# The row bias of attention scores: a product per unit, or the bias operand of the exponential

## The chip, the cores and the metric

The kernel runs on one core of one Trainium2 chip. The metric is the device time of one execution in microseconds (us). TensorE is called PE (its weight loads PEld), VectorE DVE, ScalarE ACT, GpSimd POOL and SyncE SP, as in the profile.

## The reference

One block on 16 sequences of 64 tokens with 512 features: cross-attention to a context of 512 rows per sequence, a selective scan (16 states), and a mixture of 16 experts of which each token takes 4. The change touches the attention alone:

```python
def proj(x, W, b):
    y = jnp.einsum('btd,ed->bte', x, W) + b
    return y.reshape(B, -1, H, DK).transpose(0, 2, 1, 3)
q = proj(Q, Wq, bq)
k = proj(K, Wk, bk)
v = proj(V, Wv, bv)
scores = jnp.einsum('bhqd,bhkd->bhqk', q, k) / jnp.sqrt(jnp.float32(DK))
attn = jax.nn.softmax(scores, axis=-1)
out = jnp.einsum('bhqk,bhkd->bhqd', attn, v)
...
x = x + _L0_xattn_ref(_layernorm(x, axis=-1), ctx_1024, ctx_1024, ...)
x = x + _L0_attn_ref(_layernorm(x, axis=-1), ...)
x = x + _L0_ffn_ref(_layernorm(x, axis=-1), ...)
```

With H = 16 and DK = 64 on rows of 512 features, the reshape folds two tokens into one set of 16 heads: the even tokens' 8 heads see the even context rows, the odd tokens' 8 heads the odd ones. The key bias bk enters a score as q·bk, one number per query row, the same for every key.

## The kernel before, in words

Everything is f32. The 16 sequences form 4 groups of 4. A group's attention has 8 units: one sequence and one parity, with 8 heads x 32 tokens = 256 query rows (two blocks of 128, `QB = 2`) against 256 keys. `UNIT0[g] + k` is the number n of unit k in group g, 0 to 31.

The program is written engine by engine; each engine runs its own list in order and waits on semaphores. PE's list for a group is `attention(g)` (lines 667 to 696). It begins with `attn_prep(g)` (593): the query projection, the products q·bk (606, eight rows by token), and the queries carried into the context's space (626), which ACT copies to `queries_ctx` (887). DVE's `key_bias(g)` (1170) spreads q·bk into `sb8`, eight rows of which each is zero except in its own head's columns, and raises `qbk_ready`. Then come the units:

- `scores(g, k)` (632): per query block four accumulating products over the 512 features (640) and a fifth (641), the bias product, with `sb8` as weights of 8 rows by 128 columns and a row of ones broadcast over 256 keys as what is moved. It raises `scores_full` (`s_full`).
- DVE's `neg_max(n)` (1180) takes the negative maximum per row from the bank. ACT's `exps(n)` (895) applies the exponential with it as bias operand and sums the rows; DVE's `invert_sums(n)` (1227) inverts the sums, and ACT's `normalise(n)` (905) applies them.
- `probs_t(n)` (645) transposes the probabilities, ACT's `copy_probs(n)` (918) copies them, and `weighted_ctx(n)` (655, products at 663) multiplies them with the context; ACT's `keep_ctx` (912) copies that.

PE's order interleaves the units: scores of k+1, weighted context of k-1, transposes of k. The scores use two banks in turn, and so do the transposes; banks 6 and 7 are handed out in turn by `job_a`, and the list `a_jobs()` (121) holds the same sequence for the counts that SP and DVE wait for.

SP loads the context of each unit twice, transposed (`load_ctx_t`, 365, two units ahead) and as rows (`load_ctx_n`, 372), and in the same list the broadcasts of the scan's B and C (`load_bc`, 395). POOL clears the memory of the experts' inputs with 40 transfers, about 1 MB each, five per unit from the end of unit 7's scores to the end of unit 14's (1520 to 1526); they wait for `s_full`.

During the attention of groups 1 to 3, DVE also runs the scan of the group before. Its 16 states (`scan_step`, 1232) each take four passes over 128x2048: u times B (1241), the scan (1244), times C (1247), and the sum (1251). One state falls to each attention unit, and the unit's `neg_max` and `invert_sums` stand on DVE before and after the scan instruction (lines 1442 to 1454). ACT computes the state's decay (998) between the unit's exponentials and copies. Group 0's attention has no scan beside it. After the attention of a group follow projections, a convolution and the inputs of its scan; after group 3, the last scan and the experts (62 blocks).

On DVE, `step` makes each operation wait for the one before; `neg_max` had no such step.

## Time and profile before

| | us |
|---|---|
| median of 3 runs | 1388.53 |
| the runs | 1385.58, 1388.53, 1398.92 |
| the profiled execution | 1391.52 |
| its span, first to last instruction | 1389.8 |

The stages in the span: attention of group 0 from about 35 to 115 us; of group 1 from 217 to 370; of group 2 from 474 to 600; of group 3 from 714 to 840; the experts from about 957 us. PE's granted clock averages 0.876 of full speed. Numbers in the rows of the trace are start and length in us; "x8" counts instructions; what stands in square brackets is the idle time before the first of them and what ended it.

### The profile page before, as it was taken

To read this page: it belongs to the slowest core of one execution; us is meant where nothing else is said; L and a number is where in the kernel's file an instruction comes from. 1 tells how busy PE (TensorE), PEld (TensorE's weight loads), DVE (VectorE), ACT (ScalarE), POOL (GpSimd) and SP (SyncE) were. 2 spreads that over 40 slices of the span, in tenths; PEclk is the share of its full clock that TensorE was granted. 3 is DMA by queue.
4 is the path that set the end of the run, shared out by engine and by line. 5 is a ranking of instruction groups with operands and counts; after the bars stand their busy time and mean duration, and the time that the engine had idled before them with its cause. 6 is when DMAs were issued, how large, how long until landed. Compare 5 with 4: busy or idle time off the path is not lost.

```text
span 1389.8 us, 12665 instructions
## 1 busy us (share of the span) xinstructions
PE 1067.9 (77%) x3996; PEld 693.3 (50%) x3996; DVE 990.1 (71%) x934; ACT 610.4 (44%) x1350; POOL 126.6 (9%) x113
## 2 busy tenths in 40 slices
PE   6996754866597569769657776935999999989993
PEld 4774633645374346547435554632445454545451
DVE  1201399877989999997899998885999994313312
ACT  4442564434275545526645553632554532223221
POOL 0010002211000023000003300012000000223102
PEclk9998987777798788779978978956999999999997
DMA  7346005999310044330004414018899994999994
GB/s 269 106 147 262 17 16 195 403 396 346 136 36 8 17 128 146 97 139 14 15 18 128 151 38 145 8 40 291 317 355 366 356 363 144 367 342 406 409 402 122
DMA packets 114033, 266.15 MB, mean 192 GB/s; under 512 B 10160, under 2 KB 43056, under 8 KB 113968
## 3 DMA queue, kind: packets, MB, share of 16 engines
q1 hardware_dynamic: 98096, 207.16, 42.8%
q0 software_dynamic: 15872, 58.20, 10.8%
q8 instruction: 32, 0.52, 0.2%
q14 instruction: 33, 0.27, 0.1%
HBM read 197.03 MB, written 68.29 MB: 191 GB/s over the span
## 4 chain that ended last, share of the span: by engine, by line
DVE 43%; PE 37%; DMA 9%; ACT 6%; issue 3%; POOL 1%; SPq 0%; POOLq 0%; DVEq 0%; ACTq 0%
DVE state L1244 14%; PE bank L745 10%; DVE state L1241 7%; DVE y_acc L1251 7%; PE bank L713 7%; DVE state L1247 6%; PE bank L766 5%; PE bank L640 4%; DMA ctx<-in_ctx_t 4%; PE bank L663 3%; DMA queries_ctx<-in_dt_t 2%; ACT decay L998 2%; PE bank L735 1%; DMA bc_bcast<-bc_scratch 1%; PE bank L641 1%
## 5 line engine op out<-in xcount | busy, mean ns | idle before, releaser
L1244 DVE TENSOR_TENSOR_SCAN state<-decay,state 128x2048 f32<-128x2048 f32 x64 | 282.9, 4420 | 13.2 <-ACT decay L998 12.2
L745 PE MATMUL bank<-expert_w,block_x_t 128*128 128x512 f32 x496 | 228.6, 604 | 10.0 <-ACT block_x_t L1048 10.0
L640 PE MATMUL bank<-ctx,queries_ctx 128*128 128x256 f32 x512 | 153.9, 453 | 43.2 <-ACT queries_ctx L887 22.8
L640 PEld LDWEIGHTS bank<-ctx,queries_ctx 128*128 128x128 f32 x512 | 110.3, 227 | 76.7 <-ACT queries_ctx L887 25.0
L1251 DVE TENSOR_TENSOR y_acc<-y_acc,state 128x2048 f32<-128x2048 f32 x64 | 146.6, 2291 | 1.9
L663 PE MATMUL bank<-probs,ctx 128*128 128x256 f32 x512 | 133.5, 419 | 18.2 <-ACT probs L922 13.8
L1247 DVE TENSOR_TENSOR state<-state,bc_bcast 128x2048 f32<-128x2048 f32 x64 | 146.1, 2283 | 1.1
L745 PEld LDWEIGHTS bank<-expert_w,block_x_t 128*128 128x128 f32 x496 | 91.8, 195 | 103.9 <-issue 91.8
L998 ACT ACTIVATE decay<-delta_odd,params 128x256 f32<-128x256 f32 x256 | 106.3, 497 | 80.9 <-DVE state L1244 71.3
L1534 POOL DMA_INDIRECT dispatched<-ffn_x,slot x32 | 65.6, 2050 | 814.7 <-DVE slot L1333 806.2
L998 ACT ACTIVATE decay<-delta_even,params 128x256 f32<-128x256 f32 x256 | 107.0, 499 | 71.6 <-DVE state L1244 63.0
L1388 DVE SCALAR_TENSOR_TENSOR hidden<-hidden,bank 128x256 f32<-128x256 f32 x62 | 26.1, 421 | 147.4 <-ACT hidden L1052 135.7
L663 PEld LDWEIGHTS bank<-probs,ctx 128*128 128x128 f32 x512 | 104.8, 210 | 44.4 <-ACT probs L922 15.9
L766 PE MATMUL bank<-expert_w,hidden_t 128*128 128x512 f32 x248 | 117.0, 594 | 2.9 <-ACT hidden_t L1062 2.9
L713 PE MATMUL bank<-normed_t,queries_ctx 128*128 128x256 f32 x512 | 114.8, 387 | 4.8 <-DMA queries_ctx<-in_dt_t 3.6
L713 PEld LDWEIGHTS bank<-normed_t,queries_ctx 128*128 128x128 f32 x512 | 98.5, 194 | 22.8 <-DMA queries_ctx<-in_dt_t 6.3
L1241 DVE TENSOR_TENSOR state<-u_even,bc_bcast 128x2048 f32<-128x2048 f32 x32 | 73.3, 2292 | 20.6 <-DMA bc_bcast<-bc_scratch 19.5
L1052 ACT ACTIVATE hidden<-bank 128x256 f32<-128x256 f32 x62 | 23.6, 380 | 139.3 <-PE bank L745 134.5
L766 PEld LDWEIGHTS bank<-expert_w,hidden_t 128*128 128x128 f32 x248 | 46.8, 190 | 61.1 <-issue 57.4
L915 ACT ACTIVATE queries_ctx<-bank 128x512 f32<-128x512 f32 x64 | 36.2, 587 | 87.9 <-PE bank L663 87.9
L1241 DVE TENSOR_TENSOR state<-u_odd,bc_bcast 128x2048 f32<-128x2048 f32 x32 | 73.3, 2290 | 1.2 <-DMA bc_bcast<-bc_scratch 0.2
L1058 ACT ACTIVATE block_y<-bank 128x512 f32<-128x512 f32 x62 | 36.9, 595 | 72.1 <-PE bank L766 69.5
(184 smaller groups left out, 1284.9 us busy)
## 6 DMA issues: line engine op xcount, KB each, us to landing
dispatched<-ffn_x POOLq DMA_DIRECT2D x38, 1024.0 KB, 16.7
expert_w<-in_eg_t SPq DMA_DIRECT2D x62, 512.0 KB
expert_w<-in_eu_t SPq DMA_DIRECT2D x62, 512.0 KB
expert_w<-in_ed_t SPq DMA_DIRECT2D x62, 512.0 KB
ctx<-in_ctx_t SPq DMA_DIRECT2D x32, 512.0 KB, 7.1
ctx<-in_ctx_n SPq DMA_DIRECT2D x32, 512.0 KB, 4.1
bc_bcast<-bc_scratch SPq DMA_DIRECT2D x64, 256.0 KB, 5.3
block_x<-dispatched SPq DMA_DIRECT2D x62, 256.0 KB
```

Source lines behind the costliest of these rows:

```text
L640: pe.matmul(o, QT[g][:, k, c, qb * P:(qb + 1) * P], ctxT[n % 2][:, c, :], start=(c == 0), stop=False)
L663: mm = pe.matmul(b[:, cc * Q:(cc + 1) * Q], ctxN[n % 2][:, j, c * P:(c + 1) * P], probT[n % 2][:, j, :], start=(j == 0), stop=(j == KC - 1))
L713: mm = pe.matmul(b[:, kk * gt:(kk + 1) * gt], w[:, c, (k + kk) * P:(k + kk + 1) * P], xT[g][:, c, :], start=(c == 0), stop=(c == DC - 1))
L745: mm = pe.matmul(o, xbT[q % 2][:, c, :], w_gu[q % NW][:, :, c, :], start=(c == 0), stop=(c == DC - 1))
L766: mm = pe.matmul(bank[4 + q % 2][:, :], hidT[q % 2][:, c, :], w_dn[q % NW][:, c, :], start=(c == 0), stop=(c == IC - 1))
L998: ins = act.activation(dA[n % 2][:, k * gt:(k + 1) * gt], dlt[g][:, k, :], ACT.Exp, scale=par[:, c:c + 1])
L1058: act.activation(yb[q % NX], bank[4 + q % 2][:, :], ACT.Copy).then_inc(y_rdy, 1)
L1241: step(dve.tensor_tensor(h3, u[g], bs, ALU.mult))
L1244: dve.tensor_tensor_scan(h, dA[n % 2][:, 0:sw], h, 0.0, ALU.mult, ALU.add).then_inc(scan_rd, 1)
L1247: step(dve.tensor_tensor(h3, h3, cs, ALU.mult))
L1251: dve.tensor_tensor(acc_[:, 0:sw], acc_[:, 0:sw], h, ALU.add).then_inc(step_done, 1)
L1534: pool.indirect_dma_start(xd[WAVE_OF[c]], bass.IndirectOffsetOnAxis(slot[:, i:i + 1].bitcast(U32), 0), fx[:, t, :], None).then_inc(dispatc ...
```

## The change

The bias product leaves `scores`. Once per group, after `attn_prep`, PE computes q·bk for every query row: sixteen products (8 units x 2 blocks) with the same 8x128 weights from `sb8`, each moving one column of ones into one column of a bank. ACT copies these 16 columns to `row_bias` and raises `row_bias_ready`. `neg_max` first takes the negative maximum of the scores without bias, then subtracts the unit's two bias columns and adds them again, each step waiting for the one before; the exponential takes the result as its bias operand. Since the bias is one number per row, it falls out of the softmax.

```diff
@@ a_jobs
+        out += [("row_bias", g)]
         for k in range(NUS[g] + 1):
@@ attn_prep, PE
                 pe.wait_ge(sb8_rdy, g + 1)
+                b = job_a()
+                for k in range(NUS[g]):
+                    for qb in range(QB):
+                        mm = pe.matmul(b[:, k * QB + qb:k * QB + qb + 1], sb8[g][:, k, qb * 4:(qb + 1) * 4, :], ones8[0:H, :],
+                                       start=True, stop=True)
+                mm.then_inc(a_full, 1)
@@ scores, PE
                     for c in range(DC):
-                        pe.matmul(o, QT[g][:, k, c, qb * P:(qb + 1) * P], ctxT[n % 2][:, c, :], start=(c == 0), stop=False)
-                    mm = pe.matmul(o, sb8[g][:, k, qb * 4:(qb + 1) * 4, :], ones8[0:H, :].to_broadcast([H, KEYS]),
-                                   start=False, stop=True)
+                        mm = pe.matmul(o, QT[g][:, k, c, qb * P:(qb + 1) * P], ctxT[n % 2][:, c, :],
+                                       start=(c == 0), stop=(c == DC - 1))
@@ attn_prep, ACT
+                b = job_a()
+                act.activation(rowb[g][:, 0:NUS[g] * QB], b[:, 0:NUS[g] * QB], ACT.Copy).then_inc(a_free, 1)
+                act.wait_ge(a_free, ja.n)
+                act.nop().then_inc(rowb_rdy, 1)
@@ neg_max, DVE
-            def neg_max(n):
+            def neg_max(g, k):
+                n = UNIT0[g] + k
+                nm = nmax[:, n % 2 * QB:(n % 2 + 1) * QB]
+                add = rowb[g][:, k * QB:(k + 1) * QB]
                 dve.wait_ge(s_full, n + 1)
-                dve.tensor_reduce(nmax[:, n % 2 * QB:(n % 2 + 1) * QB],
-                                  bank[n % 2][:, :].rearrange("p (b k) -> p b k", b=QB), AX_X, ALU.max,
-                                  negate=True).then_inc(nm_rdy, 1)
+                step(dve.tensor_reduce(nm, bank[n % 2][:, :].rearrange("p (b k) -> p b k", b=QB), AX_X, ALU.max, negate=True))
+                if k == 0:
+                    dve.wait_ge(rowb_rdy, g + 1)
+                step(dve.tensor_tensor(nm, nm, add, ALU.subtract))
+                dve.tensor_tensor(nm, nm, add, ALU.add).then_inc(nm_rdy, 1)
```

PE's list at the start of group 0, before, from the last product of `attn_prep` (L626) to the first weighted context (L663); an f32 product is one row's instruction here:

```order
L626 MATMUL bank<-q_t,attn_weights 128x256 x32
L640 MATMUL bank<-ctx,queries_ctx 128x256 x4
L641 MATMUL bank<-ones,normed 128x256
L640 MATMUL bank<-ctx,queries_ctx 128x256 x4
L641 MATMUL bank<-ones,normed 128x256
L640 MATMUL bank<-ctx,queries_ctx 128x256 x4
L641 MATMUL bank<-ones,normed 128x256
L640 MATMUL bank<-ctx,queries_ctx 128x256 x4
L641 MATMUL bank<-ones,normed 128x256
L651 MATMUL bank<-params,probs 128x128 x4
```

The same place in the changed kernel, whose L630, L650, L660 and L672 are L626, L640, L651 and L663 of before, and whose L638 is the new product:

```order
L630 MATMUL bank<-q_t,attn_weights 128x256 x32
L638 MATMUL bank<-ones,normed 128x1 x16
L650 MATMUL bank<-ctx,queries_ctx 128x256 x16
L660 MATMUL bank<-params,probs 128x128 x4
L650 MATMUL bank<-ctx,queries_ctx 128x256 x8
L672 MATMUL bank<-probs,ctx 128x256 x8
```

The four bias products of the first two units have become sixteen one-column products ahead of them, and the scores of a unit stand without a gap.

DVE's list in group 2, before, one attention unit with its scan state (the scan, L1244, is listed under its instruction's own name):

```order
L1241 TENSOR_TENSOR state<-u_odd,bc_bcast 128x2048
L1182 TENSOR_REDUCE neg_max<-bank 128x2
L1244 SCALAR_TENSOR_TENSOR state<-decay,state 128x2048
L1230 RECIPROCAL row_sum<-row_sum 128x2
L1247 TENSOR_TENSOR state<-state,bc_bcast 128x2048
L1251 TENSOR_TENSOR y_acc<-y_acc,state 128x2048
```

The same unit in the changed kernel (L1260, L1199, L1263, L1249, L1266 and L1270 are those lines now):

```order
L1260 TENSOR_TENSOR state<-u_odd,bc_bcast 128x2048
L1199 TENSOR_REDUCE neg_max<-bank 128x2
L1202 TENSOR_TENSOR neg_max<-neg_max,row_bias 128x2
L1203 TENSOR_TENSOR neg_max<-neg_max,row_bias 128x2
L1263 SCALAR_TENSOR_TENSOR state<-decay,state 128x2048
L1249 RECIPROCAL row_sum<-row_sum 128x2
L1266 TENSOR_TENSOR state<-state,bc_bcast 128x2048
L1270 TENSOR_TENSOR y_acc<-y_acc,state 128x2048
```

Two small operations stand between the maximum and the scan.

## Rows read from the trace of the kernel before

**Rows 1.** The page, part 1: busy time, share of the span, instructions.

```profile
PE 1067.9 (77%) x3996; PEld 693.3 (50%) x3996; DVE 990.1 (71%) x934; ACT 610.4 (44%) x1350; POOL 126.6 (9%) x113
```

**Rows 2.** The chain that ended last, whole span: start, us, what.

```profile
325.90 19.64 DMA bc_bcast<-bc_scratch
...
550.34 4.34 DVE state L1244
```

**Rows 3.** The chain followed back in the window from 60 to 130 us.

```profile
64.43 1.73 PE bank L640 x8
66.16 0.63 PE bank L641 x2
66.79 1.92 PE bank L640 x8
...
69.34 3.65 PE bank L663 x16
...
73.42 1.73 PE bank L640 x8
```

**Rows 4.** Stretches: length, then busy (x) of PE, PEld, DVE, ACT, POOL; PEclk; DMA.

```profile
447.40:449.30 1.90, 1.81 (x16) 1.84 (x16) 1.87 (x2) 1.28 (x1) 0.00 (x0) 1.00 0.00 0
913.30:916.90 3.60, 3.56 (x16) 3.49 (x16) 3.57 (x2) 0.00 (x0) 0.00 (x0) 0.50 0.00 0
35.60:100.00 64.40, 64.40 (x282) 48.50 (x283) 11.45 (x28) 26.65 (x63) 2.98 (x5) 1.00 0.35 115
477.80:482.70 4.90, 4.90 (x11) 3.02 (x10) 4.83 (x3) 2.40 (x6) 0.00 (x0) 0.50 0.00 0
```

**Rows 5.** Groups by line: shapes, count | busy us, mean ns | idle before.

```profile
L641 PEld LDWEIGHTS bank<-ones,normed 8*128 8x128 f32 x128 | 20.4, 199 | 25.3 <-issue 25.3
...
L568 PE MATMUL bank<-gate_weights,probs 128*128 128x16 f32 x32 | 3.9, 262 | 1.8 <-ACTq L845 1.8
...
L568 PEld LDWEIGHTS bank<-gate_weights,probs 128*128 128x128 f32 x32 | 3.7, 192 | 2.2 <-ACT probs L837 2.2
```

**Rows 6.** Timeline: the weight loads of one bias product in group 0.

```profile
66.09 0.29 PEld L641 LDWEIGHTS bank<-ones,normed 8*128 8x128 f32 x2 [0.33 <-issue]
```

**Rows 7.** Timeline: POOL's first clearing transfers in group 1.

```profile
223.85 3.67 POOL L1525 DMA_DIRECT2D dispatched<-ffn_x  x5 [122.89 <-PE bank L641]
```

**Rows 8.** Stretches of group 1, as rows 4; the last two are DMA share, GB/s.

```profile
223.80:304.00 80.20, 51.09 (x184) 36.48 (x182) 69.44 (x35) 34.90 (x90) 19.08 (x26) 0.77 1.01 389
304.00:324.00 20.00, 19.64 (x71) 14.13 (x71) 17.24 (x10) 10.47 (x29) 6.63 (x9) 0.83 0.87 319
```

**Rows 9.** Timeline of DVE in group 2, one unit.

```profile
525.45 0.69 DVE L1182 TENSOR_REDUCE neg_max<-bank 128x2 f32<-128x512 f32 x1
526.05 4.41 DVE L1244 TENSOR_TENSOR_SCAN state<-decay,state 128x2048 f32<-128x2048 f32 x1
530.50 0.17 DVE L1230 RECIPROCAL row_sum<-row_sum 128x2 f32<-128x2 f32 x1
530.59 2.27 DVE L1247 TENSOR_TENSOR state<-state,bc_bcast 128x2048 f32<-128x2048 f32 x1
```

**Rows 10.** Timeline of DVE in a routing step: small operations that wait for each other.

```profile
452.56 0.17 DVE L1294 TENSOR_TENSOR route_group<-route_group 128x8 f32<-128x8 f32 x1
...
452.77 0.17 DVE L1295 TENSOR_TENSOR route_group<-route_group 128x8 f32<-128x8 f32 x1
```

**Rows 11.** Timeline: the second unit's first loads and the first maximum, groups 2 and 3.

```profile
483.34 1.59 PEld L640 LDWEIGHTS bank<-ctx,queries_ctx 128*128 128x128 f32 x8 [0.33 <-issue]
...
487.28 0.69 DVE L1182 TENSOR_REDUCE neg_max<-bank 128x2 f32<-128x512 f32 x1
...
721.15 1.59 PEld L640 LDWEIGHTS bank<-ctx,queries_ctx 128*128 128x128 f32 x8 [0.33 <-issue]
...
727.20 0.69 DVE L1182 TENSOR_REDUCE neg_max<-bank 128x2 f32<-128x512 f32 x1
```

**Rows 12.** DMA issues from 40 to 105 us: count, KB each, median us to landing.

```profile
ctx<-in_ctx_t SPq DMA_DIRECT2D x8, 512.0 KB, 4.8
```

More of the change, by code:

```diff
@@ L203, in perceiver_block @@
         rsum = sb("row_sum", 2 * QB)
+        rowb_ = sb("row_bias", 2 * NU * QB)
+        rowb = [rowb_[:, g % 2 * NU * QB:(g % 2 + 1) * NU * QB] for g in range(NGR)]
         ones8 = sb("ones", 1)
@@ L308, in perceiver_block @@
         sb8_rdy = sem("qbk_ready")
+        rowb_rdy = sem("row_bias_ready")
         q_full = sem("ctx_queries_full")
@@ L1420, in _ @@
                     norm_stats(NTS[0], NTILES - NTS[0], mv1_, rstd1, NTS[0])
-                neg_max(k)
+                neg_max(0, k)
                 invert_sums(k)
@@ L1446, in _ @@
                         scan_step(g, now[0], parts=(0,))
-                    neg_max(n)
+                    neg_max(g + 1, k)
                     if now:
```

## The prediction

> **What bounds the kernel now.** I read the busy shares of the page first, then the chain of waits, then the order of time on the engine that the chain names in each stage. The shares alone don't decide: PE is busy 77% of the span and DVE 71% [rows 1]. The chain changes hands by stage. In the attention of group 0 it is on PE alone [rows 3]. In group 1 it is on DMAs, among them a broadcast of the scan's B and C that takes 19.64 us, and in groups 2 and 3 on DVE (the scan, L1244) [rows 2]. The change takes work from PE and gives DVE some, so its sign differs from stage to stage, and I add up four groups.
>
> Group 0: PE is busy for all of the stretch from 35.6 to 100 us, at a granted clock of 1.00, the 2.4 GHz level [rows 4]. In the chain one unit lasts 73.42 - 64.43 = 8.99 us [rows 3].
>
> Groups 2 and 3: DVE's instructions stand end to end, from a maximum (L1182) to the scan 0.60 us later, and from the inverse of the sums to the next product 0.09 us later [rows 9].
>
> **What it removes.** Per unit, two bias products, 64 in all (an f32 product stands in the trace as two records). In group 0 each pair of records is a piece of 0.63 us, so at least 2 x 0.63 = 1.26 us per unit goes. More goes with them, because the neighbours also slow down: eight score records take 1.73 us where they follow another full-height product, 1.92 us where they follow a bias product, and the sixteen of L663 take 3.65 us instead of 2 x 1.73 [rows 3]. Without the bias products, 32 records of the full height at 1.73/8 us make 6.92 us, and the transposes keep their 8.99 - 4.91 - 3.65 = 0.43 us: 7.35 us instead of 8.99, or 1.64 us less. Bounds: 1.26 and 1.64. I take 1.64, since 1.73 is a row of the same form. Eight units: -13.1 us (bounds -10.1 and -13.1).
>
> What could be late next there is the load of the transposed context for the unit after the next. It lands 4.8 us after its issue [rows 12]. It is issued behind a weighted context, and a set of transposes, scores and one more weighted context stand before its reader: 0.43 + 3.46 + 3.46 = 7.3 us. So it stays hidden.
>
> **What it adds on PE.** Once per group, ahead of the first scores, sixteen one-column products, thus 32 loads of 8x128 weights and 32 records with one column each. The trace has no such product. The nearest row is L568, with sixteen records of sixteen columns: its 16 loads take 1.84 us at a granted clock of 1.00 and 3.49 us at 0.50, which is 1.2 GHz [rows 4]. So 32 cost 3.7 us at the upper level and 7.0 us at the lower. From below, a price near nothing: the loads of a bias pair start so close together that both take 0.29 us [rows 6], so 32 would take some 32 x 0.11 = 3.5 us even then. From above, load and product one after the other: 0.19 + 0.26 us from L568's means [rows 5], or 14.4 us for the 32.
>
> Two pages speak of this price, and not alike. The Trainium skill, TensorEngine Tiling (Array Packing), section Instruction Overhead, says that a product of one column takes as long as one of sixty, some 60 cycles; by that alone the 32 would take an estimated 0.8 us and the sum would come out 3 us lower in group 0. The Trainium skill, TensorE: Matmul & The Clock Gate, section LDWEIGHTS (loading the stationary operand), has the load's time go by the columns of the weights and not by their rows, so that eight rows save nothing; this speaks against the change, and the trace agrees (mean load of 199 ns for 8 rows, 192 ns for 128 [rows 5]).
>
> In group 0, PE came from dense work at 2.4 GHz, so I take 3.7 us, all of it on the path, since PE is the bound: **group 0: -13.1 + 3.7 = -9.4 us**. If PE comes out of the sparse row-bias products at half clock, the scores behind them pay: in group 2 PE still ran at 0.50 from 477.8 to 482.7 us, in the midst of its first scores [rows 4]. Such a stretch of 4.9 us would give back half of itself, 2.5 us.
>
> **Group 1.** 35 of the 40 clearing transfers of 1 MB start here, five per unit, the first five at 223.85 us when the first unit's scores are done [rows 7]. From then to 304 us the DMA engines are full (share 1.01, 389 GB/s), and to 324 us nearly (0.87) [rows 8]. The group ends when that traffic has passed. DVE waits for the broadcasts at its end [rows 2], so the added DVE work of this group, eight units of 0.43 us (below), is covered. What moves is the start: the first scores come 3.7 to 7.0 us later behind the row bias, and 1.3 to 1.6 us earlier without the products, a shift of +2.1 to +5.7 us. Faster scores can later fill the unused 13% of 20 us, at most 2.6 us. Bounds -0.5 and +5.7; I take **group 1: +2 us**, from the middle of the shift less most of the 2.6.
>
> **What it adds on DVE.** Per unit, a wait on the maximum's own result and two 128x2 operations, each waiting for the one before. Before, the scan started 0.60 us after the maximum, which itself lasts 0.69 [rows 9]. Two dependent operations of 128x8 start 0.21 us apart (L1294 and L1295), 0.17 us of work and 0.04 us of wait [rows 10]. Now: 0.69 + 0.04 for the maximum, 0.21 for the subtraction, and 0.09 from the addition to the scan, as from the inverse to the product behind it [rows 9]: 1.03 us, or 0.43 us more. Queued behind these on DVE are the scan and all further states; in groups 2 and 3 nothing covers it. Per group 8 x 0.43 = 3.4 us. ACT's exponentials also start later by that, but wait for DVE already.
>
> Then the first unit of either group. DVE comes to its maximum at 487.28 us in group 2 and 727.20 us in group 3; the scores were complete at 483.34 and 721.15 us, where the next unit's loads begin [rows 11], so PE has 3.9 and 6.05 us to spare. It gains two products (1.3 us) and loses the row bias, here at half clock, 7.0 us. Group 2: 7.0 - 1.3 - 3.9 = 1.8 us of new DVE wait; group 3: none. **Group 2: +5.2 us, group 3: +3.4 us.** At full clock there is no new wait, and group 2 falls to +3.4.
>
> The new wait on the row bias before the first subtraction is covered: ACT's copy of sixteen columns follows the row bias at once, while PE needs several us for the scores that DVE waits for anyway. The copy takes one step of the two banks in turn, which are free then. After 860 us nothing changes.
>
> **The sum.** -9.4 + 2 + 5.2 + 3.4 = +1.2 us. The profiled execution took 1391.5 us (span 1389.8 and 1.7 around it), so 1392.7 us; the median of the runs lies 3.0 us below that execution, at 1388.5, which gives 1389.7. I say **1390 us**: the change trades PE time where PE is the bound for DVE time where DVE is, and comes out even.
>
> **Rivals.**
>
> *Faster.* PE also sets group 1's pace, and its eight units give 1.64 us each there: -13.1 + 3.7 = -9.4 in place of +2, and no new wait in group 2: -9.4 - 9.4 + 3.4 + 3.4 = -12 us, 1376.5. For it: units of group 1 do wait for PE, as the release of the clears shows [rows 7]. Against it: the DMA share of 1.01 [rows 8].
>
> *Slower: the one-column products don't overlap.* Their loads would wait for the product before, at 0.45 us each (above). By the share of each clock that I took, 32 loads cost p x 32 in group 0, 1.5 times that in group 1 and twice that in groups 2 and 3: together 208p, against 13.1 + 3.5 + 5.2 + 7.35 us of gains and slack in the four groups, with 6.8 us of DVE work on top: 208p - 22. At 0.45 us that is +72 us, 1460 us, and it passes 1% from p = 0.17 us on; L568 shows 0.115. Against it, the two loads of a bias pair lie 0.11 us apart although both use the same eight rows [rows 6]. By the Trainium skill, TensorE: Matmul & The Clock Gate, section Part 3 (What overlaps and what doesn't), a load lies beside a running product only in another group of rows, which would make this rival the forecast; the trace disagrees, since eight loads and eight full-height products of the scores fit in 1.73 us [rows 3].
>
> *PE's gain in group 0 is taken by another wait* (the context's load or the softmax between two products). Then only the costs stay: 3.7 + 2 + 5.2 + 3.4 = +14 us, 1403 us. Against it: within a unit of group 0 the chain never leaves PE [rows 3], and PE is busy for 64.40 of 64.40 us [rows 4].
>
> **Chances.** A measurement of this kernel tells about 1% (14 us) from no change. Forecast 0.74 (0.02 of it beyond 1% on each side), faster rival 0.11 (0.06 beyond 1%), one-column products in series 0.05, gain taken 0.10 (half beyond 1%). That makes faster by over 1%: 0.08; within 1%: 0.80; slower: 0.12. The range, from the bounds: below, -13.1 + 3.5 in group 0, -0.5 in group 1 and 6.8 give -3.3 us, and the faster rival -12: 1377. Above, -10.1 + 3.7 + 2.5 in group 0, +5.7, +5.2 and +3.4 give +10.4, 1399, and the rival that takes the gain reaches 1403. So 1377 to 1403 us.
>
> **What would show it.** Right: a unit of group 0 at 7.3 to 7.7 us; 32 loads of 8x128 in about 3.7 us ahead of the first scores; 1.03 instead of 0.60 us from the maximum to the scan on DVE, and no wait but at the start of group 2; group 1 as long as before, within 4 us. Wrong: one-column loads further than 0.17 us apart; a group 1 shorter by 10 us; PE in group 0 waiting for contexts or for the copied probabilities.

## The result and the profile after

| | before | changed |
|---|---|---|
| median | 1388.05 us | 1381.2 us |
| runs | 1383.52 to 1398.92 (12) | 1376.26 to 1386.78 (12) |
| ratio, 95% interval | | 0.9937 [0.9912, 0.9962] |
| span of the profiled execution | 1389.8 us | 1376.4 us |

The change makes the kernel 0.6% faster: 8.7 us by the ratio (5.3 to 12.2 by its interval), 6.9 us by the medians. The forecast was +1.2 us. The spans of the two profiled executions differ by more, 13.4 us.

I divided both traces at DVE's instructions: a stage is a group's attention, from the spread of q·bk (`key_bias`, L1176) to the first addition to the tokens (L1190), with what DVE scans beside it.

| us | before | changed | difference | forecast |
|---|---|---|---|---|
| stage of group 0 | 99.9 | 95.1 | -4.8 | -9.4 |
| group 1 | 166.0 | 154.7 | -11.3 | +2 |
| group 2 | 146.8 | 150.0 | +3.2 | +5.2 |
| group 3 | 146.9 | 151.1 | +4.2 | +3.4 |
| all else of the span | 830.2 | 825.5 | -4.7 | 0 |

The four stages sum to -8.7 us, as much as the ratio gives. I see nothing of the change in the rest: the part behind group 3 took 543.3 us in the profiled execution before, 538.6 in the changed kernel, and 539.2 to 547.3 in the profiles of the fifteen kernels below, whatever their attention was. I count it as variation between executions.

The page of the changed kernel, part 1, answers to [rows 1]: PE lost 26 us of busy time, DVE won 10.5 us with 64 more instructions.

```profile
PE 1041.9 (76%) x3996; PEld 710.0 (52%) x3996; DVE 1000.6 (73%) x998; ACT 610.2 (44%) x1354; POOL 128.2 (9%) x113
```

The chain of the changed kernel from 50 to 70 us, answering to [rows 3]:

```profile
56.20 3.46 PE bank L650 x16
59.65 3.45 PE bank L672 x16
63.10 0.44 PE bank L660 x4
63.54 3.46 PE bank L650 x16
```

A unit of group 0 lasts 63.54 - 56.20 = 7.34 us, where 7.35 was worked out. The units are right; what the forecast missed in group 0 stands at its start. First the weight loads of the one-column products, from the timeline:

```profile
34.09 5.21 PEld L638 LDWEIGHTS bank<-ones,normed 8*128 8x128 f32 x32 [1.59 <-ACT queries_ctx L896]
```

Then stretches there, with the columns of [rows 4]; the third last number is PE's granted clock:

```profile
34.00:36.00 2.00, 1.91 (x17) 1.91 (x18) 0.00 (x0) 0.04 (x1) 0.00 (x0) 0.99 0.00 0
36.00:42.00 6.00, 6.00 (x23) 5.48 (x23) 0.00 (x0) 1.47 (x2) 0.00 (x0) 0.50 0.00 0
42.00:44.00 2.00, 2.00 (x9) 1.70 (x8) 0.00 (x0) 0.00 (x0) 0.00 (x0) 0.80 0.00 0
44.00:100.00 56.00, 53.08 (x260) 46.07 (x258) 14.09 (x45) 29.93 (x73) 3.94 (x5) 1.00 0.54 177
```

The products begin at 2.4 GHz (0.99); from 36 to 42 us the clock stands at 1.2 GHz (0.50), and it returns between 42 and 44 us, in the first scores. The first 18 loads start 0.11 us apart, the other 14 start 0.21 us apart. So the row bias takes 5.2 us instead of 3.7, and the scores behind it pay too: the first two units' take 8.8 us (39.31 to 48.1) instead of 4 x 1.73 = 6.9.

DVE in group 2, one unit, answering to [rows 9]:

```profile
484.05 0.69 DVE L1199 TENSOR_REDUCE neg_max<-bank 128x2 f32<-128x512 f32 x1
484.78 0.16 DVE L1202 TENSOR_TENSOR neg_max<-neg_max,row_bias 128x2 f32<-128x2 f32 x1
484.97 0.16 DVE L1203 TENSOR_TENSOR neg_max<-neg_max,row_bias 128x2 f32<-128x2 f32 x1
485.05 4.42 DVE L1263 TENSOR_TENSOR_SCAN state<-decay,state 128x2048 f32<-128x2048 f32 x1
```

Maximum to scan now takes 1.00 us, 0.40 more than before; eight units make the 3.2 us by which group 2 is longer. Group 3 adds another wait of 1.1 us in its routing.

Group 1 is the surprise. The clears answer to [rows 7]:

```profile
224.56 7.36 POOL L1544 DMA_DIRECT2D dispatched<-ffn_x  x10 [130.89 <-PE bank L650]
...
318.83 1.46 POOL L1544 DMA_DIRECT2D dispatched<-ffn_x  x2 [31.86 <-issue]
```

and two stretches of it to [rows 8] (the last two numbers are DMA share and GB/s):

```profile
224.50:304.00 79.50, 53.37 (x199) 43.55 (x198) 73.53 (x48) 37.32 (x97) 19.09 (x26) 0.81 1.00 387
304.00:318.00 14.00, 9.84 (x36) 8.09 (x36) 12.62 (x10) 6.44 (x18) 0.00 (x0) 0.76 0.86 339
```

The traffic is as full as before, 1.00 at 387 GB/s against 1.01 at 389, and still the group is 11 us shorter. DVE's busy time in such a stretch rose. The end of the traffic doesn't go with the end of the group either: the last clear lands at 348.4 us before and the stage ends at 368.5; in the changed kernel these are 353.6 and 350.8. So the traffic's passing was not what set the end. What did is in the chain from 217 to 372 us of the kernel before, which I had read over the whole span only:

```profile
256.06 16.38 DMA ctx<-in_ctx_t
272.48 1.99 PE bank L640 x8
274.47 0.63 PE bank L641 x2
275.10 1.92 PE bank L640 x8
277.02 0.63 PE bank L641 x2
277.65 3.67 PE bank L663 x16
281.33 0.37 SPq L377
281.70 0.04 issue
281.74 1.04 SPq L401
282.78 0.04 issue
282.83 21.49 DMA ctx<-in_ctx_t
304.36 2.98 PE bank L640 x8
307.33 1.15 PE bank L641 x2
308.48 3.70 PE bank L640 x8
312.19 0.63 PE bank L641 x2
312.81 3.65 PE bank L663 x16
```

It is a ring. A transposed context lands; PE makes the scores with it, bias products included, and the weighted context of the unit before; only that frees the buffer for which SP waits with the next context rows (L377); behind that wait in SP's list stand a broadcast (L401) and the next transposed context (L369); these land 16 to 21 us later beside the clears, and PE goes on. PE is idle for part of the ring and in its chain all the same. The ring in the changed kernel, from the chain over the same window:

```profile
247.43 17.32 DMA ctx<-in_ctx_t
264.75 0.04 issue
264.79 5.33 PE bank L650 x16
270.12 3.47 PE bank L672 x16
273.60 0.37 SPq L381
...
274.56 18.47 DMA ctx<-in_ctx_t
293.03 0.04 issue
293.07 6.53 PE bank L650 x16
299.61 3.47 PE bank L672 x16
```

The landings of the group's eight transposed contexts take about what they took (median 17.8 us before, 16.1 in the changed kernel). PE's piece, scores and weighted context, is as long in the first turn shown (8.8 us from 272.48, 8.8 from 264.79) and shorter in the second (12.1 us from 304.36, 10.0 from 293.07). By PE's timeline the six sets of scores of units 2 to 7 take 6.8, 9.5, 5.2, 7.4, 8.5 and 5.1 us before, and 5.6, 5.6, 5.3, 6.5, 6.5 and 6.0 in the changed kernel: 42.5 against 35.5 us. DVE's waits for broadcasts fall. They stand in the table of waits (engine, line, releaser: us, times, longest), 215 to 360 us, before:

```profile
DVE state L1241 <- DMA bc_bcast<-bc_scratch: 19.5, 6, 6.7
```

and changed:

```profile
DVE state L1260 <- DMA bc_bcast<-bc_scratch: 6.0, 4, 2.4
```

This is the whole difference. Group 1's stage less all of DVE's waits in it is 166.0 - 21.3 = 144.7 us before and 154.7 - 6.7 = 148.0 in the changed kernel; over all seventeen profiles it is 144.6 to 144.9 us without the two small DVE operations and 147.8 to 148.1 with them. So DVE's added work shows in full here too, 3.3 us, and the waits fell by 14.6.

### The profile page after: what moved, and what is told of

It is laid out like the page before. It is cut to its first block, busy times and chain, and to the rows that moved or that the text cites. A ratio compares the mean times of both kernels' runs of the same rounds, so it can differ in the third digit from the quotient of the medians.

```text
span 1376.4 us, 12741 instructions
## 1 busy us (share of the span) xinstructions
PE 1041.9 (76%) x3996; PEld 710.0 (52%) x3996; DVE 1000.6 (73%) x998; ACT 610.2 (44%) x1354; POOL 128.2 (9%) x113
## 4 chain that ended last, share of the span: by engine, by line
DVE 46%; PE 36%; DMA 7%; ACT 6%; issue 3%; POOL 1%; SPq 0%; POOLq 0%; DVEq 0%; ACTq 0%
DVE state L1263 15%; PE bank L754 10%; DVE y_acc L1270 7%; DVE state L1260 7%; DVE state L1266 7%; PE bank L722 7%; PE bank L775 5%; PE bank L650 4%; PE bank L672 3%; DMA ctx<-in_ctx_t 3%; DMA queries_ctx<-in_dt_t 2%; ACT decay L1011 2%; PE bank L744 1%; PE bank L733 1%; DVE neg_max L1199 1%
## 5 line engine op out<-in xcount | busy, mean ns | idle before, releaser
L1263 DVE TENSOR_TENSOR_SCAN state<-decay,state 128x2048 f32<-128x2048 f32 x64 | 283.0, 4422 | 14.7 <-ACT decay L1011 13.7
L754 PE MATMUL bank<-expert_w,block_x_t 128*128 128x512 f32 x496 | 225.3, 597 | 11.4 <-ACT block_x_t L1061 11.2
L650 PE MATMUL bank<-ctx,queries_ctx 128*128 128x256 f32 x512 | 153.5, 468 | 22.9 <-DMA ctx<-in_ctx_t 22.9
L1270 DVE TENSOR_TENSOR y_acc<-y_acc,state 128x2048 f32<-128x2048 f32 x64 | 146.6, 2291 | 1.9
L1266 DVE TENSOR_TENSOR state<-state,bc_bcast 128x2048 f32<-128x2048 f32 x64 | 146.1, 2283 | 1.1
L650 PEld LDWEIGHTS bank<-ctx,queries_ctx 128*128 128x128 f32 x512 | 122.4, 245 | 46.8 <-DMA ctx<-in_ctx_t 24.0
L672 PE MATMUL bank<-probs,ctx 128*128 128x256 f32 x512 | 130.0, 412 | 18.8 <-ACT probs L935 14.1
L672 PEld LDWEIGHTS bank<-probs,ctx 128*128 128x128 f32 x512 | 106.3, 209 | 37.7 <-ACT probs L935 16.2
L722 PEld LDWEIGHTS bank<-normed_t,queries_ctx 128*128 128x128 f32 x512 | 99.6, 196 | 23.1 <-DMA queries_ctx<-in_dt_t 6.1
L1260 DVE TENSOR_TENSOR state<-u_even,bc_bcast 128x2048 f32<-128x2048 f32 x32 | 73.3, 2292 | 7.2 <-DMA bc_bcast<-bc_scratch 6.0
L1260 DVE TENSOR_TENSOR state<-u_odd,bc_bcast 128x2048 f32<-128x2048 f32 x32 | 73.3, 2290 | 0.9
L660 PE MATMUL bank<-params,probs 128*128 128x128 f32 x128 | 24.6, 325 | 61.0 <-ACT probs L921 61.0
```

What stands on the lines that cost most here:

```text
L650: mm = pe.matmul(o, QT[g][:, k, c, qb * P:(qb + 1) * P], ctxT[n % 2][:, c, :], start=(c == 0), stop=(c == DC - 1))
L672: mm = pe.matmul(b[:, cc * Q:(cc + 1) * Q], ctxN[n % 2][:, j, c * P:(c + 1) * P], probT[n % 2][:, j, :], start=(j == 0), stop=(j == KC - 1))
L722: mm = pe.matmul(b[:, kk * gt:(kk + 1) * gt], w[:, c, (k + kk) * P:(k + kk + 1) * P], xT[g][:, c, :], start=(c == 0), stop=(c == DC - 1))
L754: mm = pe.matmul(o, xbT[q % 2][:, c, :], w_gu[q % NW][:, :, c, :], start=(c == 0), stop=(c == DC - 1))
L1260: step(dve.tensor_tensor(h3, u[g], bs, ALU.mult))
L1263: dve.tensor_tensor_scan(h, dA[n % 2][:, 0:sw], h, 0.0, ALU.mult, ALU.add).then_inc(scan_rd, 1)
```

## The experiments

Three theories for group 1 were tried. **A**: the row bias delays the first clears, and the nine last ones then fall behind the broadcasts that DVE needs. **B**: PE's shorter units are in the chain; later this was put as the ring above. **C**, the forecast's: the traffic alone sets the group. "Before" in each batch of runs lay at 1388.9 to 1389.9 us (median). A profile shows one execution; stages of unchanged groups repeat within 2 us from profile to profile.

| kernel | median us | ratio [95%] | stages 0 to 3, us |
|---|---|---|---|
| change in group 1 alone | 1383.9 | 0.9938 [0.99, 0.9976] | 100.0, 154.9, 146.8, 146.9 |
| in group 0 alone | 1383.35 | 0.9953 [0.9913, 0.9993] | 94.0, 167.4, 146.9, 147.4 |
| in groups 2 and 3 alone | 1398.1 | 1.004 [1.0011, 1.007] | 100.0, 167.6, 150.0, 151.0 |
| clears held | 1388.83 | 0.9987 [0.9956, 1.0017] | 100.4, 158.5, 146.9, 146.9 |
| row bias added, product kept, group 1 | 1389.69 | 1.0001 [0.9983, 1.0019] | 99.8, 168.7, 146.8, 146.9 |
| row bias behind the first scores | 1387.54 | 0.9986 [0.9965, 1.0007] | 95.5, 155.4, 150.0, 150.1 |
| the same, group 1 alone | 1382.19 | 0.9963 [0.9937, 0.9988] | 99.6, 161.2, 146.8, 146.9 |
| no bias at all | 1369.92 | 0.9852 [0.9824, 0.9879] | 88.2, 158.2, 146.9, 147.0 |
| clears spread | 1383.45 | 0.9947 [0.9923, 0.9971] | 110.8, 153.1, 146.8, 146.9 |
| SP's list reordered, before | 1387.45 | 0.998 [0.9958, 1.0001] | 99.9, 164.7, 148.3, 148.4 |
| SP's list reordered, changed | 1386.51 | 0.9981 [0.9961, 1.0001] | 95.2, 163.0, 151.6, 151.3 |
| rows loaded by ACT, before | 1378.06 | 0.9928 [0.9904, 0.9953] | 100.0, 145.5, 146.8, 146.8 |
| rows loaded by ACT, changed | 1379.93 | 0.9936 [0.9918, 0.9955] | 95.3, 148.1, 150.0, 151.0 |
| product twice, group 1 | 1386.76 | 0.9993 [0.9979, 1.0008] | 99.7, 163.2, 146.8, 146.8 |
| rows loaded by ACT, no bias | 1359.57 | 0.9799 [0.9771, 0.9827] | 87.3, 144.9, 146.8, 146.8 |

**Where the gain lies: the change in some groups only.**
The edit against the changed kernel, at the scores; the row bias, ACT's copy and the two small DVE operations get the same condition. `NEWG` is (1,), (0,) and (2, 3) in the three kernels.

```diff
-                                       start=(c == 0), stop=(c == DC - 1))
+                                       start=(c == 0), stop=(c == DC - 1 and g in NEWG))
+                    if g not in NEWG:
+                        mm = pe.matmul(o, sb8[g][:, k, qb * 4:(qb + 1) * 4, :], ones8[0:H, :].to_broadcast([H, KEYS]),
+                                       start=False, stop=True)
```

> The change in group 1 alone; groups 0, 2 and 3 keep the bias product per unit. Stage 1 loses 8 to 12 us by both theories (by A through the row bias that delays the first scores and with them the clears; by B through the eight units), the other stages stay within 2 us; the total falls by 8 to 12 us. If stage 1 stays at 166 us, its gain came from group 0's earlier end, and both theories fall.

> The change in group 0 alone. Stage 0 loses 4.8 us as in the changed kernel (eight units of 1.64 less the row bias of 5.2 and scores that start at half clock), stage 1 stays at 166 us within 2 us by both theories, since everything in it moves together; the total falls by 4 to 6 us.

> The change in groups 2 and 3 alone. By the reading of DVE there, each of stages 2 and 3 grows by 3.2 us, and stage 3 perhaps by 1 more, as in the changed kernel; the total grows by 6 to 8 us. If the stages stay as before, DVE's two operations are hidden and the time of the changed kernel has another cause.

Measured, by the ratios on a kernel of 1390 us: -8.6, -6.5 and +5.6 us, together -9.5, where the whole change gave -8.7. The parts add up within their intervals of 4 to 6 us either way. By the stages group 1 has the largest part: -11.1 us, against -5.9 in group 0.

**Theory A: the start of the clears.** First the kernel before with group 1's first five clears held one unit longer:

```diff
                 n = CLEAR_UNITS[i * len(CLEAR_UNITS) // len(CLEARS)]
+                n = 10 if n == 9 else n
```

> The kernel before with one edit on POOL: the first five clearing transfers of group 1 wait until two units' scores are done instead of one. PE, DVE and ACT do what they did. A stage is counted on DVE from a group's key-bias operation to its first addition to x_tokens: before 99.9, 166.0, 146.8 and 147.0 us for groups 0 to 3, after the change 95.1, 154.7, 150.0 and 151.2. Theory A (group 1 got shorter because its clearing transfers began later against the scan, so that the last nine of them fall behind the last broadcasts that DVE waits for): stage 1 loses 4 to 12 us here too, with no product removed. Theory B (group 1 got shorter because PE paces it and each unit's scores are shorter): stage 1 stays at 166 us within 2 us.

In its profiled execution stage 1 fell to 158.5 us, as A has it, but that execution took 1382.3 us and the median is 1388.8: the runs as a whole show no gain that can be told from none, and leave room for 6 us. Then the cost of the change without its relief: row bias and copy in group 1, and the bias product kept.

As an edit of the kernel before:

```diff
@@ attn_prep, PE
+                if g in NEWG:
+                    b = job_a()
+                    for k in range(NUS[g]):
+                        for qb in range(QB):
+                            mm = pe.matmul(b[:, k * QB + qb:k * QB + qb + 1], sb8[g][:, k, qb * 4:(qb + 1) * 4, :], ones8[0:H, :],
+                                           start=True, stop=True)
+                    mm.then_inc(a_full, 1)
```

with ACT's copy under the same condition. DVE's two operations are not in this kernel, though the expectation names them: DVE has 934 instructions, as before. It lacks their cost of some 3 us, which makes the case for A easier.

> The kernel before with the sixteen one-column products, ACT's copy and the two small VectorE operations added in group 1 only, and the bias product kept in every unit (the new columns then carry nothing that the softmax keeps). PE has only the cost in group 1 and none of the relief. Theory A (group 1 became shorter because its first clears fell later): the clears start 2 to 7 us later against the group, as in the changed kernel, so stage 1 is 155 to 159 us instead of 166, and the time is 6 to 10 us under before, ratio 0.993 to 0.996. Theory B (group 1 became shorter because each unit of PE did): stage 1 is 166 to 173 us, ratio 1.000 to 1.005. Stages 0, 2 and 3 as before (100, 147, 147) by both.

1.0001: no gain, though the clears begin 31.2 us after `key_bias`, later than the 28.5 us of the changed kernel. Against the kernel with the change in group 1 alone it differs by the bias products and DVE's two operations, so the gain needs the products gone; A by itself has fallen. The other way about, relief with clears that start early:

```diff
                 attn_prep(g)
                 scores(g, 0)
+                row_bias(g)          # the sixteen products, out of attn_prep
```

> The changed kernel with the sixteen one-column products moved behind the first unit's scores in every group. The first scores, and with them the first clears of group 1, then come some 1.3 to 2 us earlier than before. Theory A (later clears): stage 1 is back at 163 to 168 us; with 92 to 95 us in stage 0 and 149 to 151 in stages 2 and 3 the time is about that of before, ratio 0.997 to 1.001. Theory B (shorter units on PE): stage 1 stays at 150 to 157 us, ratio 0.988 to 0.993. By both, the scores of group 0's first unit run at the upper clock again, so that stage 0 is about 2 us under the 95.1 of the changed kernel.

> The change in group 1 only, with the one-column products behind the first unit's scores, so that the clears start early. With the products in front, group 1 alone gave a ratio of 0.994 (stage 1 154.9 us). Theory B: stage 1 is 153 to 157 us and the ratio 0.992 to 0.996, as it is with them in front. Theory A in part (with shorter units the later start of the clears is worth some 4 us): ratio 0.996 to 0.999, stage 1 over 157 us.

In both, the clears start 20 to 21 us after `key_bias`, no later than before (21.4). The second kernel, with the change in group 1 alone, still gains (0.9963, stage 161.2 us); both values are in the ranges expected of A in part, though the interval overlaps that of the products in front (0.9938). The first, in all groups, has its ratio, 0.9986, in the range expected of A and its stage, 155.4 us, in that of B, in an execution of 1380.7 us against a median of 1387.5. So a later start may add some 4 to 6 us to the relief; this is not settled.

The first of the two also tried the clock in group 0, and missed: stage 0 was 95.5 us where 92 to 95 were expected. PE's timeline there:

```profile
34.95 3.72 PE L652 MATMUL bank<-ctx,queries_ctx 128*128 128x256 f32 x16 [1.19 <-ACT queries_ctx L899]
38.60 4.69 PE L640 MATMUL bank<-ones,normed 8*128 8x1 f32 x32
43.23 6.05 PE L652 MATMUL bank<-ctx,queries_ctx 128*128 128x256 f32 x16
```

The first unit's scores now take 3.7 us, but the second unit's, behind the products, 6.05. Whatever follows the one-column products pays; moving them doesn't help.

**The relief without the cost.** The bias product left out of the kernel before, with nothing in its place.

```diff
-                        pe.matmul(o, QT[g][:, k, c, qb * P:(qb + 1) * P], ctxT[n % 2][:, c, :], start=(c == 0), stop=False)
-                    mm = pe.matmul(o, sb8[g][:, k, qb * 4:(qb + 1) * 4, :], ones8[0:H, :].to_broadcast([H, KEYS]),
-                                   start=False, stop=True)
+                        mm = pe.matmul(o, QT[g][:, k, c, qb * P:(qb + 1) * P], ctxT[n % 2][:, c, :],
+                                       start=(c == 0), stop=(c == DC - 1))
```

> The kernel before with the bias product left out and nothing in its place: the bias is one number per query row and falls out of the softmax. q.bk and sb8 are still made. Clears of group 1 start some 1.5 us earlier than before. Stage 0: 8 x 1.64 = 13 us less, 87 us. Stages 2 and 3 as before, 147 us. Theory A: stage 1 stays at 163 to 168 us, so 13 us under before, ratio 0.990. Theory B: PE has less to do in group 1 than in the changed kernel, stage 1 is 150 to 155 us, 25 us under before, ratio 0.982.

Between the two theories in time: 0.9852, 20.5 us. Stage 0 is 11.7 us shorter, so in the changed kernel the row bias takes 95.1 - 88.2 = 6.9 us of group 0. Groups 2 and 3 gain nothing from PE, as forecast. Group 1 is 158.2 us, shorter than A has it and longer than B, in an execution of 1380.1 us, which is 10 us above the median.

**Less traffic in group 1.** Half of the clears go out in group 0.

```diff
-CLEAR_UNITS = range(8, 16)
+CLEAR_UNITS = range(1, 17)
```

> The kernel before with the 40 clears issued two or three per unit from the first unit of group 0 on, instead of five per unit from the end of unit 7 on, so that 20 of them lie in group 0, where the DMA share was 0.35. Theory A and every theory in which the clearing traffic sets group 1: VectorE's waits for the broadcasts in stage 1 (19.5 us before) nearly go, stage 1 is 147 to 155 us, stage 0 stays at 100 because PE sets it; ratio 0.987 to 0.992. A theory in which PE alone paces group 1, traffic or not: stage 1 stays at 163 to 168 us, ratio 1.000.

Group 1 fell to 153.1 us without any change on PE, and the transposed contexts landed in 12.6 us (median) instead of 17.8, so the clears do set how long a landing takes. But group 0 grew by 10.9 us, which I had not expected: PE waited there for transposed contexts, 7.3 us in three waits, which it did not do before.

**Opening the ring.** In SP's list the context rows go one place later, so that broadcasts and transposed contexts don't stand behind PE's weighted context:

```diff
                     load_ctx_t(n + 1)
-                    load_ctx_n(n)
                     for s in unit_states(g, k):
                         load_bc(g * NS + s + 2)
+                    if k >= 1:
+                        load_ctx_n(n - 1)
+                load_ctx_n(UNIT0[g + 1] + NUS[g + 1])
```

> The kernel before with one edit in SP's list for groups 1 to 3: the broadcast of the scan's B and C, and behind it the next transposed context, no longer stand behind the context rows of a unit, which wait for PE's weighted context; those rows are loaded one place later. Theory B, now as a ring: a transposed context lands, PE makes scores and a weighted context, only then SP issues the next loads, and these land 12 to 17 us later beside the clears. Freed of that order the loads go out 4 to 8 us sooner per unit, VectorE's waits for the broadcasts in group 1 (19.5 us before) fall under 8, stage 1 is 150 to 157 us, ratio 0.988 to 0.994. Theory C (the clears' traffic alone sets group 1, whoever issues what when): stage 1 stays at 163 to 168 us, ratio 1.000. Stages 0, 2 and 3 as before by both.

> The changed kernel with the same edit in SP's list. Theory B: PE's shorter units have nothing left to give in group 1, since the loads no longer wait for them; stage 1 is about that of the kernel before with the edit, with 0 to 4 us of VectorE work on top (150 to 158 us), and the change is worth -5 (group 0) + 7 (groups 2 and 3) = about nothing between the two: the ratio to the unedited kernel before is within 0.004 of the one of the kernel before with the edit. Theory C: stage 1 as in the changed kernel, 155 us, and the change keeps its 8 to 11 us in group 1 between the two edited kernels.

DVE's waits for broadcasts went altogether, but the stage did not follow: 164.7 and 163.0 us, a miss for B as it was put there. PE has a new wait in both kernels, at its weighted contexts: in the first (L665) 30.1 us in seven waits. The longest stands at the group's end, in the chain from 325 to 350 us:

```profile
338.55 0.49 ACT probs L924
339.04 10.09 issue
349.13 1.19 PE bank L665 x2
```

ACT's copy of the probabilities is done, and the profile names no releaser; what is left for L665 to wait for is the rows, which SP issued one place later, from 334.81 us on, and which took 14 us and more to land. One wait had been traded for another. So ACT was given the rows' load, right behind its copy of the weighted context that frees the buffer:

```diff
@@ keep_ctx, ACT
+                n = UNIT0[g] + k + 2
+                if UNIT0[1] + 1 <= n < 2 * NB:
+                    rows = ctx_n[n // 2].rearrange("(j p two) d -> two p j d", p=P, two=2)
+                    act.dma_start(ctxN[n % 2], rows[n % 2]).then_inc(ctxN_in[n % 2], 16)
@@ SP, groups 1 to 3
-                    load_ctx_n(n)
```

> The kernel before with one edit: in groups 1 to 3 ACT issues the load of a unit's context rows, right behind its copy of the weighted context that frees the buffer; SP's list keeps only the broadcasts and the transposed contexts, so neither stands behind PE's weighted context any more, and the rows are not late as they were when SP loaded them one place later. Theory B (ring through PE and SP's list): VectorE's waits for the broadcasts in group 1 stay near 0, PE has no new wait for context rows, stage 1 is 148 to 156 us, ratio 0.987 to 0.993. Theory C (traffic alone): stage 1 at 163 to 168 us, ratio 1.000.

> The changed kernel with the same edit on ACT and SP. Theory B: with the ring open the change is worth nothing in group 1 any more (its VectorE operations cost 3 us there): stage 1 is 0 to 4 us above that of the kernel before with the edit, and over the four groups the change is worth -5 + 3 + 7 = +5 us at most and 0 at least between the two edited kernels, where it is worth -8 to -9 between the unedited ones. Theory C: the change keeps its 8 to 11 us in group 1.

Group 1 falls to 145.5 us in the kernel with the bias product on PE, with the clears in the same units; DVE waits for 0.6 us in the whole stage. Three stretches of equal length show why; 260 to 300 us of the kernel before, of the one with ACT's loads, and of the one with the product twice (below), columns as in [rows 8]:

```profile
260.00:300.00 40.00, 31.03 (x109) 22.02 (x109) 29.68 (x15) 15.44 (x40) 8.07 (x11) 0.78 1.03 410
```

```profile
260.00:300.00 40.00, 32.47 (x133) 23.57 (x132) 39.52 (x21) 20.95 (x54) 8.07 (x11) 0.96 1.03 374
```

```profile
260.00:300.00 40.00, 29.26 (x121) 22.12 (x120) 33.00 (x16) 17.53 (x45) 8.07 (x11) 0.95 1.03 397
```

At the same DMA share of 1.03, DVE goes from 29.68 busy us in 40 to 39.52: the group is now bound by DVE, like groups 2 and 3. C has fallen with this. Not all of it stays: by the ratio the kernel gains 10 us only. The weights of the projections (`in_dt_t`) are loaded at the group's end, and the last clears, still under way, make their landing longer. In the chain, before:

```profile
369.88 10.84 DMA queries_ctx<-in_dt_t
```

and with ACT's loads:

```profile
348.38 17.26 DMA queries_ctx<-in_dt_t
```

In the changed kernel the same edit gives 148.1 us, 2.6 us more: its DVE operations, and no gain from PE. That was the ring's forecast. Between the edited kernels the ratios, 0.9928 and 0.9936, overlap; the change is worth nothing there that the runs can tell, where it is worth 8.7 us between the unedited ones. This fits the ring but doesn't single it out: once DVE bounds the stage, nothing on PE can show in it.

**More PE time in the ring.** The bias product made twice in group 1 (twice the bias in each score of a row, which the softmax drops).

```diff
-                    mm = pe.matmul(o, sb8[g][:, k, qb * 4:(qb + 1) * 4, :], ones8[0:H, :].to_broadcast([H, KEYS]),
-                                   start=False, stop=True)
+                    for i in range(2 if g == 1 else 1):
+                        mm = pe.matmul(o, sb8[g][:, k, qb * 4:(qb + 1) * 4, :], ones8[0:H, :].to_broadcast([H, KEYS]),
+                                       start=False, stop=(i == (1 if g == 1 else 0)))
```

> The kernel before with the bias product of group 1 made twice per query block (twice the bias in every score of a row, which the softmax does not keep). If PE's time per unit is in the chain of group 1 (theory B), taking it out gave 9 to 11 us and putting it in once more costs 5 to 13: stage 1 is 171 to 179 us, ratio 1.004 to 1.009. If PE is covered by the traffic (theory C, and the forecast), stage 1 stays at 164 to 168 us, ratio 0.998 to 1.002.

A miss for B: 0.9993, no cost. The third of the stretches above shows a granted clock of 0.95 instead of 0.78, and the six sets of scores, with four records more each, take 44.6 us, against 42.5 before and 46.7 in the kernel with the change in group 0 alone, whose group 1 is that of before. So PE's piece of the ring did not grow by more than it varies, and the dose that I wanted was not given. That the added products held the clock up is my reading; no run isolates it. So B's own test stays open: taking PE work out shortened the group, and no run has put PE time in.

**The best version.** No bias product, and the rows loaded by ACT.

> The kernel before without the bias product (the bias falls out of the softmax) and with the context rows loaded by ACT. Both theories: stage 0 at 88 us, stages 2 and 3 at 147. Theory B: stage 1 at 147 to 154 us, ratio 0.976 to 0.982, the fastest of all kernels here. Theory C: as without the bias product alone, 0.985.

1359.57 us, 0.9799 [0.9771, 0.9827], the fastest of all: 28 us under the kernel before, and some 20 under the changed one. Group 1 takes 144.9 us here against 145.5 with the bias product, so with the rows on ACT's list PE's relief no longer counts in it. The bias is the same for all keys of a row, so the reference's result needs neither the product nor the row bias.

## Why the prediction was wrong

It had the time even, and the change brings 8.7 us. Step by step:

- **Group 1 failed, and with it the sum.** The step was "The group ends when that traffic has passed", and the +2 us worked out from it. The DMA share of 1.01 [rows 8] was right, and its reading wrong: the stage ended 20.1 us behind the last clear's landing before and 2.8 us ahead of it in the changed kernel, and with ACT's loads the same share goes with a stage 20 us shorter. The traffic makes each landing long; how long DVE waits for them depends on the order of SP's list, and through it on PE. That the added DVE work of this group is covered was wrong as well: it shows with 3.3 us, under waits that fell by 14.6. The rival *Faster* had the direction, -9.4 us, and in part the mechanism (PE paces group 1); group 1 alone measured -8.6 by its ratio, and -11.1 in the profile. What the later start of the clears adds, and what PE time put in would cost, stays open. I gave the rival 0.11, because I took a full resource for the bound. The releaser of the clears, PE [rows 7], was the hint.
- **Group 0's relief held, its cost was mis-sized.** 7.34 us per unit against 7.35; without any row bias the stage gained 11.7 us, inside the bounds of 10.1 and 13.1. The term of 3.7 us for the row bias measured 6.9: 5.2 for the loads, some 1.9 for scores at half clock behind them. Of the 4.6 us by which the group missed, 3.2 are this term and 1.4 the relief. Both parts of the cost had a bound in the text (7.0 at the lower level, 2.5 for the scores). The price of a load was right at either level (3.7/32 and 7.0/32 against 0.11 and 0.21 us); I chose the upper clock, "PE came from dense work", and the granted clock fell to 0.50 with 14 of the 32 loads still to come.
- **Groups 2 and 3**: 0.40 us per unit against 0.43 was right, 3.2 us in group 2. The new wait of 1.8 us at its start didn't come. Group 3 has 1.1 us more than the eight units, the wait in its routing.
- *Slower: the one-column products don't overlap*: loads stand 0.11 us apart at 2.4 GHz and 0.21 at 1.2 in group 0; 0.45 would be no overlap. The rival has fallen.
- *The gain taken by another wait* did not come either: no new wait for contexts in group 0.

The errors in groups 0 and 1 have opposite signs, +4.6 and -13.3 us, so the total missed by 8 to 9 us only. That it lay within the range is luck.

## What to carry to other kernels

A DMA share of 1.0 doesn't say that a stage ends with its traffic. Look at what each load waits for before it is issued: if that is an engine's result, engine and landing time add up in a ring, the engine's work can count although it idles, and moving that one wait to another queue can bring a stage more than less work on the engine does (here, for a load issued by ACT, 20 us of the stage and 10 of the kernel, where the change brought that stage 11). Follow the chain inside the stage, not only over the span. And look first whether the work is needed at all.

## What the runs showed of the hardware

- In the one-column products PE's clock falls from 2.4 to 1.2 GHz right behind dense work, though PE is busy all the time (0.99 at 34 to 36 us, 0.50 at 36 to 42), and the next dense products pay some 2 us until it rises. In group 1 the 32 products took 6.98 us at the lower level (0.50 from 210 to 217.5 us).
- POOL stops after the 31st of its 40 clears, and where they go out five per unit it issues the last nine 15 to 43 us later. In all seventeen profiles it goes on 0.68 us after the 31st clear has landed. What is issued behind these nine can land late: the broadcast of 19.64 us [rows 2], but not in the changed kernel, where the one issued at 327.9 us took 8.9. Why POOL stops there, no run shows.
- Beside the clears a transposed context of 512 KB lands in 17.8 us (median of group 1 before), with half of the clears moved away in 12.6, and in group 0 in 4.8 [rows 12].
- 32 more bias records in group 1 went with a higher granted clock there (0.95 instead of 0.78 from 260 to 300 us). The six sets of scores grew by 2.1 us only (42.5 to 44.6), so PE records put in where PE idles don't come back one to one.
